# TensorE's order in a state-space mixer: z's projection and state 2's input made in alternating halves

**Trace summary.** How to read it: one execution, slowest core, us unless ns; L and a number is a source line. 1 busy time by engine, 2 the same in 40 slices (tenths; PEclk the granted TensorE clock), 3 DMA queues, 4 the chain that set the end, 5 groups by cost and what they waited for, 6 DMA issues and landing times. The chain is left out here.

```text
span 1167.4 us, 25817 instructions
## 1 busy us (share of the span) xinstructions
PE 1053.4 (90%) x8346; PEld 885.3 (76%) x8346; DVE 1032.0 (88%) x1971; ACT 1008.0 (86%) x2143; POOL 898.8 (77%) x648
## 2 busy tenths in 40 slices
PE   7699999899999999999999999889888877999990
PEld 3588887788878888888788887877566556999990
DVE  6999999899999999999999999998589987677773
ACT  3889999899999999999999999986589985678882
POOL 2599999799999999999899998978226666445455
PEclk9899999999999999999999999989899998999995
DMA  7534234243333434334344333343376657876640
GB/s 207 186 112 116 101 119 114 88 128 97 119 99 115 120 107 117 117 97 125 98 121 123 96 105 93 113 140 108 79 174 166 163 137 199 269 240 239 230 159 27
DMA packets 151747, 156.57 MB, mean 134 GB/s; under 512 B 47137, under 2 KB 97059, under 8 KB 151615
## 3 DMA queue, kind: packets, MB, share of 16 engines
q1 hardware_dynamic: 146270, 142.30, 41.7%
q0 software_dynamic: 5344, 12.63, 3.0%
HBM read 111.42 MB, written 23.20 MB: 115 GB/s over the span
## 5 line engine op out<-in xcount | busy, mean ns | idle before, releaser
L1169 POOL TENSOR_TENSOR cm<-rows_or_blocks 128x1024 f32<-128x1024 f32 x256 | 604.4, 2372 | 77.2 <-DVE rows_or_blocks L982 75.3
L982 DVE TENSOR_TENSOR_SCAN rows_or_blocks<-abuf,hstate,bank_pair 128x512 f32<-128x512 f32 x512 | 612.1, 1260 | 16.7 <-PE bank_pair L511 6.6
L534 PE MATMUL bank_pair<-ident,cm 128*128 128x128 f32 x2048 | 252.6, 273 | 1.2 <-POOL cm L1169 1.2
L534 PEld LDWEIGHTS bank_pair<-ident,cm 128*128 128x128 f32 x2048 | 229.9, 141 | 10.6 <-issue 8.5
L778 ACT ACTIVATE abuf<-xg_or_delta,aneg 128x512 f32<-128x512 f32 x256 | 166.6, 713 | 4.2 <-DVE rows_or_blocks L982 3.4
L778 ACT ACTIVATE abuf<-delta,aneg 128x512 f32<-128x512 f32 x256 | 166.3, 712 | 4.2 <-DVE rows_or_blocks L982 4.2
L514 PE MATMUL bank_pair<-ident,ub 128*128 128x128 f32 x1024 | 135.9, 275 | 11.2 <-ACT ub L789 6.9
L514 PEld LDWEIGHTS bank_pair<-ident,ub 128*128 128x128 f32 x1024 | 117.7, 143 | 29.6 <-issue 19.6
L429 PE MATMUL bank_pair<-xnT,rows_or_blocks 128*128 128x512 f32 x256 | 124.3, 602 | 3.8 <-ACT vs_or_uT L768 2.0
L2446 POOL DMA_INDIRECT out<-res,tokens x71 | 73.8, 1040 | 65.8 <-DVE res L2417 45.2
L789 ACT ACTIVATE ub<-vs_or_uT,bT 128x256 f32<-128x256 f32 x256 | 108.6, 498 | 0.2
(11 more groups left out here) (300 smaller groups left out, 1959.9 us busy)
## 6 DMA issues: line engine op xcount, KB each, us to landing
rows_or_blocks<-c_rows SPq DMA_DIRECT2D x256, 256.0 KB, 3.2
w_of_tile<-w SPq DMA_DIRECT2D x71, 256.0 KB
rows_or_blocks<-routed SPq DMA_DIRECT2D x71, 128.5 KB
xT_and_rstd<-in_xt SPq DMA_DIRECT2D x16, 257.5 KB, 3.7
xres<-in_x SPq DMA_DIRECT2D x16, 256.0 KB, 4.2
x_rows<-x1t SPq DMA_DIRECT2D x16, 256.0 KB, 3.7
xg_or_delta<-x_rows SPq DMA_DIRECT2D x16, 256.0 KB
v_rows<-vs_or_uT SPq DMA_DIRECT2D x16, 256.0 KB
```

What stands on the lines that cost most here:

```text
L534: mm = pe.matmul(ps_y[j // 2][:, (j % 2 * CH + c) * P:(j % 2 * CH + c + 1) * P], cm[:, n % CM_RING, c, j * P:(j + 1) * P], ident[:, :], is ...
L982: dve.tensor_tensor_scan(hbuf[:, n % RING, c, :], abuf[:, n % RING, c, :], ps_bx[n % 2 * CH + c][:, :], hstate[:, bass.ds(g * (NST * CH) + ...
L1169: pool.tensor_tensor(cm[:, n % CM_RING, :, :], hbuf[:, n % RING, :, :], c, ALU.mult).then_inc(s_cm, 1)
```

**Timings so far.**

| what | value |
|---|---|
| median of 3 runs | 1169.56 us |
| lowest and highest | 1167.77 and 1171.08 us |
| the profiled execution's own time | 1169.17 us |
| its span in the profile | 1167.4 us |
| granted TensorE clock, mean | 0.971 |
| TensorE matmul, busy | 1053.4 us (90%) |
| VectorE, busy | 1032.0 us (88%) |
| ScalarE, busy | 1008.0 us (86%) |
| GpSimd, busy | 898.8 us (77%) |
| scans on VectorE (L982), busy | 612.1 us |

**Reference program.**

```python
xz = x @ W_in.T                       # x is layer-normed, (8, 1024, 128)
xc, z = jnp.split(xz, 2, axis=-1)     # 256 channels each
xc = silu(causal_conv4(xc) + conv_b)
delta, Bm, Cm = split(xc @ W_x.T)     # rank 64, 16 states, 16 states
delta = softplus(delta @ W_dt.T + b_dt)
deltaA = jnp.exp(delta[..., None] * A)
BX = delta[..., None] * Bm[:, :, None, :] * xc[..., None]
# h[t] = deltaA[t] * h[t-1] + BX[t], for each channel and state
y = jnp.einsum('bldn,bln->bld', hs, Cm) + Dp * xc
out = y * silu(z) @ W_out.T
```

**Patch.** z_turned makes one half of z's projection at a call, and state_in takes the list of channel blocks that it makes. In slot 0 TensorE makes state 1's input and z's first half, as before, but no longer z's second half. In slot 1 it makes the first channel block of state 2's input, then z's second half, and then the second channel block. Everything else stands as it was, the other engines' programs included.

```diff
--- before.py
+++ after.py
@@ -431,20 +431,19 @@
                 if taps[-1] == TAPS - 1:
                     mm.then_inc(s_xc_mm, 1)
 
-            def z_turned(g):
-                if isinstance(g, int) and g == STEPS - 1:
+            def z_turned(g, half):
+                if isinstance(g, int) and g == STEPS - 1 and half == 0:
                     pe.wait_ge(s_ut, STEPS)
                     pe.wait_ge(s_osc, STEPS - 2)
                 if not past(g, 1):
                     pe.wait_ge(s_ut, 1)
-                for half in range(2):
-                    if past(g, 1) and has(g + 1):
-                        pe.wait_ge(s_xc, 2 * (g + 1) + 1 + half)
-                    for j in (2 * half, 2 * half + 1):
-                        l = TAPS - 1 + j * P
-                        mm = pe.matmul((m1, m0)[half][:, j % 2 * DI:(j % 2 + 1) * DI], xnT[:, parity(g), l:l + P],
-                                       w_in[:, DI:], start=True, stop=True)
-                    mm.then_inc(s_z_mm, 1)
+                if past(g, 1) and has(g + 1):
+                    pe.wait_ge(s_xc, 2 * (g + 1) + 1 + half)
+                for j in (2 * half, 2 * half + 1):
+                    l = TAPS - 1 + j * P
+                    mm = pe.matmul((m1, m0)[half][:, j % 2 * DI:(j % 2 + 1) * DI], xnT[:, parity(g), l:l + P],
+                                   w_in[:, DI:], start=True, stop=True)
+                mm.then_inc(s_z_mm, 1)
 
             def f_dbc(f):
                 if past(f, 1):
@@ -482,7 +481,7 @@
                                           u[parity(f)][:, c, j * P:(j + 1) * P], ident[:, :])
                 mm.then_inc(s_ut_mm, 1)
 
-            def state_in(g, n):
+            def state_in(g, n, halves=range(CH)):
 
                 k = g * NST + n
                 if n == 0:
@@ -502,7 +501,7 @@
                     pe.wait_ge(s_diag, g * len(DIAGONAL) + DIAGONAL.index(n) + 1)
                 else:
                     pe.wait_ge(s_ub, g * (NST // 2) + n // 2 + 1)
-                for c in range(CH):
+                for c in halves:
                     if past(k, 2):
                         pe.wait_ge(s_scan, 2 * (k - 2) + c + 1)
                     for j in range(TT):
@@ -611,12 +610,16 @@
                         turn_y(g - 1)
                     if n == 6:
                         sum_skip(g)
-                    if n < NST - 1:
+                    if n == 1:
+                        state_in(g, 2, (0,))
+                        z_turned(g, 1)
+                        state_in(g, 2, (1,))
+                    elif n < NST - 1:
                         state_in(g, n + 1)
                     elif has(g + 1):
                         state_in(g + 1, 0)
                     if n == 0:
-                        z_turned(g)
+                        z_turned(g, 0)
                     if n == 1 and past(g, 1):
                         sum_state(g - 1, NST - 3)
                         sum_state(g - 1, NST - 2)
```

**Effect.** Run time went up by 0.9%.

| what | before | after |
|---|---|---|
| median | 1170.68 us (10 runs) | 1182.49 us (10 runs) |
| lowest and highest | 1167.77 and 1175.51 us | 1177.34 and 1184.60 us |
| ratio after / before | | 1.009, 95% interval 1.007 to 1.0111 |
| the profiled execution, its span | 1169.17, 1167.4 us | 1179.98, 1178.3 us |
| granted TensorE clock, mean | 0.971 | 0.975 |

A forecast was written before the change was run, and what follows sets the result against it. The prediction took VectorE's scans to pace the mixer, with ScalarE hardly less loaded. Zero gain at state 2's scan and 5.8 us lost through ScalarE's shift took 1169.5 us to 1175.4 us, range 1168.5 to 1179.5 us.

The forecast's parts named there:

- The 0.50 us wait before state 2's scan stays: VectorE at a step's start: scan 2's first scan waits for both input halves, so 0.50 us stays and the gain is zero.
- The strongest other outcome: State 2's scans start earlier, all 6.6 us of waits go, ScalarE's shift fits its margins: 1163 us; faster by over 0.3%: 0.09.
- ScalarE starts z's second half about 0.95 us later, and does not stand again before the softplus: ScalarE's gate of z's second half starts about 0.95 us later, with no standing before the softplus of the next step's block.
- The softplus and the decay of state 8 both have margins of 0.4 us, so VectorE loses up to 0.55 us a step: Logarithm before VectorE's delta, state 8's decay before its scan: 0.4 us margins; up to 0.55 us a step, 7.7 us over 14.
- only slot 8's margin was read: The 0.4 us margins at delta and state 8's scan, read in one step, set the loss of up to 0.55 us.
- a quarter was taken off: TensorE's waits elsewhere in the step take up some shift, so three quarters of 7.7 us were counted: 5.8 us.

**Why the prediction was wrong: right in direction, too small in the price of a step.**

The forecast was 1175.4 us, with 1168.5 to 1179.5 us as its range; 1182.49 us were measured. In what follows the mixer's 16 steps are counted from 0, and each has 16 slots, one for each state.

**The main cause.** The change makes the kernel slower, 1170.68 to 1182.49 us (ratio 1.009, 1.007 to 1.0111), because z's second half leaves TensorE about 0.9 us later in each of the mixer's steps. ScalarE, which takes its silu, stands 1.10 us for it instead of 0.20 us, and nothing behind it on ScalarE wins that back before VectorE needs it. VectorE is 0.71 us late by slot 12 of a step, and a step takes 48.38 instead of 47.66 us. Taking the wait away alone, by putting 1.7 us of other work of ScalarE between the silus of the two halves and leaving the alternation on TensorE as it was, brought a step back to 47.66 us and the kernel to 1171.46 us, against 1169.36 us for the kernel before on the same chip. The same reorder in the kernel before changed nothing (1168.18 us, ratio 0.9997, 0.9981 to 1.0013).

**"The 0.50 us wait before state 2's scan stays": right.** The halves of z and of state 2's input end together when the wholes did, and state 2's scan starts with the channel block whose input is made last. VectorE stood 0.51 us there in a step after the change. The strongest other outcome, that this wait vanishes and the kernel gains, did not come. In this schedule it would not have been a gain either: with the whole of state 2's input made ahead of z's second half the wait was gone, and VectorE stood 0.69 us one operation later, at the gate, for sums that TensorE makes behind both.

**"ScalarE starts z's second half about 0.95 us later, and does not stand again before the softplus": right.** Measured 0.89 us later, and no wait of ScalarE in between.

**"The softplus and the decay of state 8 both have margins of 0.4 us, so VectorE loses up to 0.55 us a step": one margin right, one misread.** By slot 8 VectorE was 0.54 us late: 0.23 us from slot 3, a place that the prediction does not have, where the scan of state 3 waits for its decay, and 0.31 us at delta, which waits for the softplus. Delta was no independent second loss; VectorE's total delay there is the shift of ScalarE less that place's margin, 0.89 - 0.54 = 0.35 us. The decay of state 8 has no such small margin: the program makes it ahead of the softplus. The four decays right behind the softplus, of which the prediction took the first for state 8's, are those of states 9 and 10; in step 9 of the profile before, state 8's decay ends 5.1 us ahead of its scan. This misreading did not move the sum, since the softplus gave the same 0.4 us.

**The step that failed: only slot 8's margin was read, and then a quarter was taken off.** The prediction took 0.4 us a step (three quarters of 0.55 us), 5.8 us in all. VectorE lost 0.71 us a step, and over the same 14 steps that is 9.9 us, beside 11.8 us between the medians and 10.5 us by the ratio. Two things were wrong in it: the margin that was missed is worth 2.2 us (9.9 us less 14 times 0.55 us), the quarter 1.9 us. First, a later place has a smaller margin. In slot 11 ScalarE copies u (delta times x), which TensorE has turned, out of a bank, TensorE's next convolution matmul waits for that bank, state 12's input stands behind that matmul on TensorE, and VectorE's product for state 12 waits for it. From the kernel before and then after the change:

```profile
503.52 1.00 ACT L768 ACTIVATE vs_or_uT<-bank_pair 128x1024 f32<-128x1024 f32 x1
...
504.90 1.02 PE L429 MATMUL bank_pair<-xnT,rows_or_blocks 128*128 128x512 f32 x2
...
505.76 0.60 PE L496 MATMUL bank_pair<-ident,bT 128*128 128x128 f32 x4
...
506.43 1.20 DVE L993 TENSOR_TENSOR bank_pair<-u,bank_pair 128x1024 f32<-128x1024 f32 x1
```

```profile
508.82 1.00 ACT L771 ACTIVATE vs_or_uT<-bank_pair 128x1024 f32<-128x1024 f32 x1
...
509.97 1.10 PE L429 MATMUL bank_pair<-xnT,rows_or_blocks 128*128 128x512 f32 x2
...
510.91 0.60 PE L495 MATMUL bank_pair<-ident,bT 128*128 128x128 f32 x4
...
511.54 1.23 DVE L996 TENSOR_TENSOR bank_pair<-u,bank_pair 128x1024 f32<-128x1024 f32 x1
```

From the copy's end to the matmul's start there are 0.38 us before and 0.15 us after. In steps 4 to 12 it is 0.36 to 0.46 us before and 0.14 us after the change, in each of them, and 0.14 or 0.15 us too in the two other kernels with a late ScalarE: the slack in front of the matmul is used up. VectorE was 0.17 us later still by slot 12. The chain itself is read from these rows and the program; no run took it away alone.

Second, nothing takes a part of the shift up. In step 9 each operation of ScalarE from that silu until it next waits for VectorE, some 40 us on, starts 0.88 to 0.90 us later than before. A delay beyond the smallest margin goes one to one into the step. Over three delays of ScalarE, 0.65, 0.89 and 1.79 us, VectorE lost 0.48, 0.71 and 1.60 us a step: each is the delay less 0.17 to 0.19 us. The first came from added work on ScalarE with TensorE's order untouched (1176.59 us, ratio 1.0054), the last from z's second half put behind the whole of state 2's input (1192.73 us, ratio 1.02), where nothing alternates at all. By this rule, with the measured 0.89 us and 14 steps, the changed kernel comes to 1179.5 us.

**What the steps do not account for.** In the profiled executions the mixer ends 8.6 us later and the whole 10.9 us later. The mixer's own gap is smaller than 14 times 0.71 us because step 3 went the other way: it took 52.41 us before and 51.67 us after. In the execution of before, TensorE's granted clock was 0.50, the lower level of 1.2 GHz, from 218.4 to 221.8 us, against 1.00 in that of after. The kernels with ScalarE's other order, one with the change and one without, had the full clock there and took 50.6 us for that step. No run shows the clock's part in this alone. Behind the mixer, six executions took between 357.0 and 363.3 us with the same program there, with no relation to the steps' length: 358.5 us before, 360.8 us after, 357.0 us in the slowest kernel of all. So some 2 us of the difference between the two profiles lie behind the mixer. The two longest, 360.8 and 363.3 us, are those of the two kernels in which TensorE alternates; with one execution of each, that does not show whether the 2 us are the change's, and the cause stays open.

**The busy shares alone do not show where it was decided.** The Trainium skill, "Perfetto Trace Analysis", section "Identifying the Most-Contended Engine", says that matmul busy time is no good measure of how close TensorE is to its limit, that the share of peak it reaches or the busy share of its weight loads are good ones, and that the engine with the highest occupancy is to be optimised first. In the profile before, TensorE's matmuls are at 1053.4 us (90%), but its weight loads at 885.3 us (76%), and with these in the comparison VectorE is first (1032.0 us, 88%). The traces agree that VectorE's delays are what makes a step longer: where it was 0.48, 0.71 and 1.60 us late by slot 12, the steps became 0.48, 0.72 and 1.60 us longer. Its own operations were left alone here, and the kernel still lost 0.9%, by a wait on ScalarE (86%). The next section of that page, "Optimization Strategy", says to find the gaps on the engine in question and what ends them. VectorE's new gaps, 0.21 us at delta among them, lead back to ScalarE, and on ScalarE to the wait that grew most: that for z's second half, from 2.7 us in 13 times to 15.5 us in 14.

**What to carry to other kernels.**

When work of one engine is reordered without a change in sum, list for each result who reads it and what that reader does next; an earlier start wins only if the reader needs no other part that ends as late as before. For a loop in which the engines run beside each other with small margins, follow the delayed engine through a whole step and take the smallest margin over the pacing engine anywhere in it, not the first one seen; here the loss a step was the delay less that smallest margin, and it came every step. If a result must come late, let its reader do other work first: 1.7 us of scaling between two silus made a delay of 0.9 us free.

**What the runs showed of the hardware.**

The alternation of 256-column and 128-column matmuls with other operands cost TensorE nothing that shows: four halves started within 478.63 to 481.25 us, 0.87, 0.89 and 0.86 us apart, and with the wait on ScalarE covered a step took the same 47.66 us as with the wholes. From the first start to the last end the four took 3.67 us (478.63 to 482.30), the two wholes 3.68 us (426.58 to 430.26). Two short activations of 0.60 and 0.27 us delayed the next one by 0.65 us, not by their sum of 0.87 us.
